# A Mamba-2 block with an MXFP4 feed-forward on eight cores: rebuilding the front and moving the weight quantisation

## The chip, the cores and the metric

The kernel runs on all 8 NeuronCores of one Trainium2 chip. The batch is split over the cores, nothing passes between them, and the time is that of the slowest core, in microseconds of device time. An execution takes 93.48 us (median of three: 94.14, 93.48, 93.40).

## The reference

Per core: 2 sequences of 256 tokens, width 256, so 512 tokens in 4 token tiles of 128. One layer:

```
x = x + mamba2(layernorm(x))                 # W_in -> z (512) | x (512) B (128) C (128) | dt (8 heads)
x = x + ffn(layernorm(x))                    # 256 -> 1024 (gelu) -> 256, both weights quantised in the call

mamba2: xBC = silu(conv4(xBC) + conv_b); dt = softplus(dt_raw + dt_bias); A = -exp(A_log)
        y   = causal decay-weighted sum over (C.B) * exp(segment sums of dt*A) * (dt*x) + D * x
        out = rmsnorm(y * silu(z)) @ W_out
ffn weights, blocks of 32 along K:
        amax = max |w|;  scale = 2^(floor(log2 amax) - 2);  q = nearest of {0,.5,1,1.5,2,3,4,6} * sign;  w' = q * scale
```

The scan over chunks of 32 of the reference is computed as blocks of 128 x 128 tokens, with a running sum of dt*A inside each sequence.

## The kernel before

The program is written out by hand: each engine has its own list of calls, in the order in which it executes them, and every dependence is a semaphore. What a call waits for stands in its helper, so a call that is not ready holds all that is queued behind it on its engine.

**Names.** PE is TensorE, DVE is VectorE, ACT is ScalarE, POOL is GpSimd, SP only issues the transfers. A product "split" in high and low parts is three fp32r products (h*h, h*l, l*h) in place of one fp32 product.

**The front** (to line 931 on PE). SP loads x (two halves), `wx` (weights of dt, B, C, x: 776 KB), `params` and `spread` (per-channel constants; rows of constants broadcast to 128 partitions), `up_raw`, `wz`, `dn_raw`, `wout`. DVE takes the moments, POOL the reciprocal root, DVE normalises, PE transposes. ACT and DVE copy the transposed tiles to SBUF (`xn_t`). B, the first x tile of weights and dt are fp32 products (`in_x_first`, `in_dt`, `in_x(1)`); the four x tiles and four z tiles are split products, whose parts ACT and POOL (weights) and ACT and DVE (`low_xn`) make. Each of the six tiles of xBC goes through `taps` (ACT), two or three `convolve` (DVE, `scalar_tensor_tensor`, 128 x 512), for tiles 0 to 3 a `last_tap` (POOL), and a silu (ACT). The softplus of dt is a chain of small instructions (`dt_in`, `dt_one` on DVE, `softplus` on ACT, `dt_end` on POOL), then `dA_by_row` (DVE), `running_sums` (PE, L700), `cs_by_row` (DVE), `cs_operands` (ACT), `spread_cs` (POOL). `stay_warm(n)` issues n products of the identity with itself whose result nobody reads (L660).

**The chunk stage.** Six blocks (three for each sequence) of decays: `chunk_decay(b)` (PE) -> Exp (ACT) -> `decayed(engine, b)`: `gmat` = decay * (C.B) (128 x 1024; blocks 1 and 4 on POOL, the others on DVE). Then `chunk_y(c)` for four token tiles, `gate` (DVE), `squares` (ACT), `sum_squares` (POOL), `out_proj` and `square_sum` (PE), `mean_square` (DVE), `rstd_gated` (POOL), `residual` (DVE), `residual_bias` (POOL), the second layernorm and `turn_x2`.

**The quantisation** of `up` and `down` (each 128 x 2048) is DVE work that is threaded through all of this: `q_odd` (upper halves of the fp32 words, lowest bit set), `q_amax` (largest magnitude of 32), `q_scales` (three small ones), `q_to_unit`, `q_clamp`, `q_up`, `q_cut`, `q_from_unit`. PE then transposes the bf16 result in four pieces (`turn_weights(0)` to `(3)`, L846; pieces 2 and 3 are of `down`) and ACT copies it out.

## Time and profile before

| what | value |
|---|---|
| median of the runs | 93.48 us (93.40 to 94.14) |
| the profiled execution | 93.09 us; its slowest core (0) spans 91.3 us |
| spans of the eight cores | 87.4 to 91.3 us |
| busy, core 0 | PE 87%, DVE 75%, ACT 53%, POOL 52% |
| moved by the transfers | 5.25 MB |

The span runs from a core's first to its last instruction; the rest of an execution's time (1.79 us here) lies around it. A row of a timeline begins with the start and the busy time; in brackets stands the idle time of the engine before it and what ended it. The start of two neighbours can lie closer than the first one's busy time, as an engine overlaps the end of one with the start of the next. An fp32 product shows as two records, an fp32r product as one.

### The profile page before, as it was taken

To read this page: it belongs to the slowest core of one execution; us is meant where nothing else is said; L and a number is where in the kernel's file an instruction comes from. 1 tells how busy PE (TensorE), PEld (TensorE's weight loads), DVE (VectorE), ACT (ScalarE), POOL (GpSimd) and SP (SyncE) were. 2 spreads that over 40 slices of the span, in tenths; PEclk is the share of its full clock that TensorE was granted. 3 is DMA by queue.
4 is the path that set the end of the run, shared out by engine and by line. 5 is a ranking of instruction groups with operands and counts; after the bars stand their busy time and mean duration, and the time that the engine had idled before them with its cause. 6 is when DMAs were issued, how large, how long until landed. Compare 5 with 4: busy or idle time off the path is not lost.

```text
span 91.3 us, 1545 instructions; the slowest of 8 cores (87.4 to 91.3 us)
## 1 busy us (share of the span) xinstructions
PE 79.9 (87%) x574; PEld 67.9 (74%) x574; DVE 68.3 (75%) x109; ACT 48.3 (53%) x88; POOL 47.2 (52%) x62
## 2 busy tenths in 40 slices
PE   0958999059997999999999999999988998999970
PEld 0957994048885888869676969589867997999960
...
DMA packets 2775, 5.25 MB, mean 57 GB/s; under 512 B 336, under 2 KB 2000, under 8 KB 2512
## 3 DMA queue, kind: packets, MB, share of 16 engines
...
q14 instruction: 3, 0.02, 0.1%
...
## 4 chain that ended last, share of the span: by engine, by line
PE 64%; DMA 15%; DVE 13%; SPq 2%; issue 1%; DVEq 1%
DMA up_raw<-up_q 15%; PE ps_d L820 8%; PE ps_z L807 7%; PE ps_t L660 5%; PE ps_m L775 4%; PE ps_m L890 4%; PE ps_z L793 4%; DVE q_top L1110 4%; DVE xbc L1051 4%; PE ps_z L876 3%; PE ps_z L680 3%; PE ps_m L778 3%; PE ps_z L890 2%; PE ps_t L745 2%; PE ps_s L846 2%; PE ps_m L876 2%
## 5 line engine op out<-in xcount | busy, mean ns | idle before, releaser
L524 ACT ACTIVATE decay<-ps_m 128x512 f32<-128x512 f32 x10 | 5.4, 595 | 7.8 <-PE ps_m L778 4.4
L660 PE MATMUL ps_d<-ident 128*128 128x128 f32 x36 | 6.5, 338 | 2.3 <-POOL ident L424 2.3
L660 PEld LDWEIGHTS ps_t<-ident 128*128 128x128 f32 x50 | 7.2, 202 | 0.8 <-issue 0.2
L820 PE MATMUL ps_d<-wout,yg 128*128 128x256 f32 x32 | 7.8, 385 | 0.1
L660 PEld LDWEIGHTS ps_d<-ident 128*128 128x128 f32 x36 | 6.0, 251 | 2.3 <-POOL ident L424 2.3
L298 POOL TENSOR_TENSOR gmat<-decay,cb_across 128x1024 f32<-128x1024 f32 x2 | 4.7, 2358 | 5.6 <-ACT decay L524 5.6
L283 POOL TENSOR_TENSOR g_l<-g_f,g_h 128x256 fp32r<-128x256 f32 (+1 forms) x3 | 3.0, 1005 | 8.9 <-ACT g_h L577 5.7
L413 POOL TENSOR_TENSOR xbc<-xbc,tap_b 128x506 f32<-128x506 f32 x4 | 4.3, 1083 | 6.2 <-DVE xbc L1051 6.2
L660 PE MATMUL ps_t<-ident 128*128 128x128 f32 x50 | 7.3, 285 | 0.0
L1051 DVE SCALAR_TENSOR_TENSOR xbc<-ps_m,params,xbc 128x510 f32<-128x510 f32 (+2 forms) x9 | 6.5, 732 | 0.0
L820 PEld LDWEIGHTS ps_d<-wout,yg 128*128 128x128 f32 x32 | 5.8, 190 | 0.9 <-issue 0.2
L807 PE MATMUL ps_z<-gmat,xdt 128*64 128x128 f32 x96 | 6.2, 278 | 0.0
L283 DVE TENSOR_TENSOR g_l<-g_f,g_h 128x512 fp32r<-128x512 f32 x6 | 5.1, 852 | 1.0 <-ACT g_h L577 0.9
L807 PEld LDWEIGHTS ps_z<-gmat,xdt 128*64 128x64 f32 x96 | 5.3, 136 | 0.4 <-issue 0.2
L680 PE MATMUL ps_d<-xn_h,wx_h 128*128 128x512 f32 x4 | 2.3, 573 | 3.3 <-DVE xn_l L303 3.3
L377 POOL TENSOR_TENSOR x1b<-x,spread 128x256 f32<-128x256 f32 x4 | 4.9, 1223 | 0.6 <-DVE x L1081 0.6
L369 POOL TENSOR_TENSOR ysq_sum<-ysq 128x256 f32<-128x256 f32 x4 | 3.9, 972 | 1.7 <-ACT ysq L535 1.7
L775 PE MATMUL ps_m<-cs_heads,cs_s 64*128 64x512 f32 x10 | 4.7, 487 | 0.0
L303 POOL TENSOR_TENSOR wx_l<-wx,wx_h 128x512 fp32r<-128x512 f32 x2 | 2.9, 1490 | 3.4 <-ACT wx_h L555 3.4
L360 POOL TENSOR_TENSOR xdt<-x_tok,dt 128x512 f32<-128x512 f32 x3 | 4.1, 1358 | 1.0 <-ACT x_tok L517 1.0
L793 PE MATMUL ps_z<-xbc,diag_d 128*128 128x128 f32 x32 | 4.3, 278 | 0.0
L476 ACT ACTIVATE xbc<-ps_m,params 128x512 f32<-128x512 f32 x4 | 3.1, 770 | 2.4 <-PE ps_m L680 2.4
...
## 6 DMA issues: line engine op xcount, KB each, us to landing
...
wx<-w_x SPq DMA_DIRECT2D x1, 776.0 KB, 7.7
...
spread<-rows SPq DMA_DIRECT2D x1, 136.0 KB, 11.0
```

The source lines that it names most:

```text
L283: engine.tensor_tensor(pair(g_l, s, p)[:, at], g_f[:, p, at], pair(g_h, s, p)[:, at].bitcast(F32), ALU.subtract).then_inc(glo[s][p], 1)
L298: engine.tensor_tensor(heads(gmat[:, j, :]), heads(decay[:, b % 2, :]), c_b.unsqueeze(1).broadcast_to([P, HEADS, P]), ALU.mult).then_inc(g ...
L377: pool.tensor_tensor(x1b[:, c, :], x1[:, c, :], dnb, ALU.add).then_inc(x1b_ok, 1)
L524: last = act.activation(decay[:, b % 2, half * 512:half * 512 + 512], ps[:, :], ACT.Exp)
L660: pe.matmul(bank[:, 0:P], ident[:, :], ident[:, :], start=True, stop=True)
L680: last = pe.matmul(ps, weights(a, k), moving(b, k), start=(k == 0 and i == 0), stop=(k == n - 1 and i == 2))
L775: last = pe.matmul(ps[:, :], cs_s[r, tok(i if i == j else SEQ_TILES)], cs_heads[r, j, half * 512:half * 512 + 512], start=True, stop=i != j)
L793: pe.matmul(ps_y[c % 2][:, tok(m)], diag_d[:, m, :], xbc[:, X_TILE + m, tok(c)], start=(m == 0), stop=False)
L807: last = pe.matmul(ps_y[c % 2][rows, m * P:(m + 1) * P], xdt[:, SEQ_TILES * s + i, h * HEAD:(h + 1) * HEAD], gmat[:, b % len(BLOCKS), h * ...
L820: pe.matmul(ps_out, yg[:, c % 2, k * P:(k + 1) * P], wout[:, k, :], start=(k == 0), stop=(k == KI - 1))
L890: last = pe.matmul(ps_down[s][t], part[:, s, f, tok(t)], wdn[:, f, :], start=(f == 0 and b == 0), stop=(f == KF - 1 and b == 1))
L1051: dve.scalar_tensor_tensor(a[:, :, back:], p[:, :, 0:SEQ - back], cw[:, j, TAPS - 1 - back:TAPS - back], a[:, :, back:], ALU.mult, ALU.add ...
```

## The change

The lists of calls are written anew from the start to the third product of chunks. What changes:

- **Rows by matmul.** `rows` is loaded to one partition (`row_in`); PE multiplies it with a row of ones (`spread_rows`) and ACT copies the 128 x 272 result out of PSUM. The broadcast transfer is gone.
- **Transfers.** `wx` is loaded in two pieces (dt, B and C first), `wz` ahead of `up_raw`.
- **Splits.** B, C and dt also become split products (`in_bc`, `in_dt`); their weights' parts and the low part of the x weights are made on DVE, both parts of z's weights on POOL. The transposed tiles are split straight out of PSUM (no `xn_t`). There are four PSUM banks for the tiles of xBC in place of three.
- **Softplus**: |v|, exp, relu and ln on ACT, the rest on POOL; DVE keeps two additions. `cs_operands` moves from ACT to DVE, one rounding step of the sums goes, tile 3's last tap goes from POOL to DVE.
- **Order of products on PE**: all x tiles, then the running sums, then all z tiles; two `stay_warm` products where there were three (three for five ahead of `skip(0)`).
- **Maxima by a tree**: `q_amax` is five `tensor_tensor` max over bf16 magnitudes (made by `q_abs`, on DVE for `up`, on ACT for `down`) in place of one `tensor_reduce`.
- **Quantisation**: nothing of it but `q_odd(0)` is left ahead of the chunk stage; the rest stands between the chunk stage's DVE calls.

On DVE, at the begin of the chunk stage, up to the first `decayed` (`gmat`), which PE's first `chunk_y` waits for. Before (L1110 is `q_amax`, L1124 `q_to_unit`, L1058 `chunk_in`):

```order
L1051 SCALAR_TENSOR_TENSOR xbc<-ps_d,params,xbc 128x2x253
L1110 TENSOR_REDUCE q_top<-dn_x 128x64
L1124 TENSOR_TENSOR up_c<-up_x,q_unit 128x2048
L1058 TENSOR_TENSOR xdt<-ps_t,dt 128x512
L298 TENSOR_TENSOR gmat<-decay,ps_s 128x1024
L1115 TENSOR_SCALAR q_top<-q_top 128x64
L1118 TENSOR_SCALAR q_unit<-q_top 128x64
L1120 TENSOR_SCALAR q_back<-q_top 128x64
```

and with the change (L1134 `q_odd`, L1086 `chunk_in`, L1138 `q_abs`, L1149 the tree, L1154 to L1159 `q_scales`):

```order
L1134 TENSOR_SCALAR up_x<-up_raw 128x2048
L1086 TENSOR_TENSOR xdt<-ps_t,dt 128x512
L1138 TENSOR_SCALAR up_c<-up_x 128x2048
L1149 TENSOR_TENSOR up_c<-up_c 128x8x128
L1149 TENSOR_TENSOR up_c<-up_c 128x8x64
L1149 TENSOR_TENSOR up_c<-up_c 128x8x32
L1149 TENSOR_TENSOR up_c<-up_c 128x8x16
L1149 TENSOR_TENSOR q_top<-up_c 128x64
L1154 TENSOR_SCALAR q_top<-q_top 128x64
L1157 TENSOR_SCALAR q_unit<-q_top 128x64
L1159 TENSOR_SCALAR q_back<-q_top 128x64
L308 TENSOR_TENSOR gmat<-decay,ps_s 128x1024
```

Nine quantising instructions now stand between `chunk_in` and the first `gmat`, where none did.

Further down on DVE, from the first chunk's gain (`x` is the residual) to `down`'s last step. Before:

```order
L1142 TENSOR_TENSOR up_x<-up_c,q_back 128x2048
L982 BN_STATS stats<-x 128x6
L1071 TENSOR_TENSOR yg<-ps_z,sz 128x512
L986 BN_AGGR mv<-stats 128x2
L1133 TENSOR_SCALAR dn_c<-dn_c 128x2048
L298 TENSOR_TENSOR gmat<-decay,ps_t 128x1024
L1138 TENSOR_SCALAR dn_c<-dn_c 128x2048
L1071 TENSOR_TENSOR yg<-ps_z,sz 128x512
L1076 TENSOR_SCALAR rstd_y<-ps_d 128x1
L994 TENSOR_SCALAR xn<-x,mv,rstd 128x256
L1081 SCALAR_TENSOR_TENSOR x<-ps_d,rstd_y,xin 128x256
L1142 TENSOR_TENSOR dn_x<-dn_c,q_back 128x2048
```

and with the change, from the same place, as many rows:

```order
L1134 TENSOR_SCALAR dn_x<-dn_raw 128x2048
L1000 BN_STATS stats<-x 128x6
L1099 TENSOR_TENSOR yg<-ps_z,sz 128x512
L1004 BN_AGGR mv<-stats 128x2
L1149 TENSOR_TENSOR dn_c<-dn_c 128x2x512
L1149 TENSOR_TENSOR dn_c<-dn_c 128x2x256
L1149 TENSOR_TENSOR dn_c<-dn_c 128x2x128
L1149 TENSOR_TENSOR dn_c<-dn_c 128x2x64
L1149 TENSOR_TENSOR q_top<-dn_c 128x64
L1154 TENSOR_SCALAR q_top<-q_top 128x64
L1157 TENSOR_SCALAR q_unit<-q_top 128x64
L1159 TENSOR_SCALAR q_back<-q_top 128x64
```

`down` is only begun here (L1134, then the tree), where before it was two steps from its end, and its eleven next instructions stand ahead of the last DVE `gmat`.

On POOL, from `diag_d` to the running sums. Before (L413 is `last_tap`, L383 to L388 `dt_end`, L405 `scale_out`):

```order
L353 TENSOR_TENSOR diag_d<-ident,params 128x512
L303 TENSOR_TENSOR wx_l<-wx,wx_h 128x512 x2
L303 TENSOR_TENSOR wz_l<-wz,wz_h 128x512 x2
L413 TENSOR_TENSOR xbc<-xbc,tap_b 128x2x253
L383 TENSOR_TENSOR e_dt<-e_dt 128x32
L385 TENSOR_TENSOR dt<-r_dt,e_dt 128x32
L388 TENSOR_TENSOR dA<-dt,spread 128x32
```

and with the change:

```order
L365 TENSOR_TENSOR diag_d<-ident,params 128x512
L419 CAST wz_h<-wz 128x512
L313 TENSOR_TENSOR wz_l<-wz,wz_h 128x512
L395 TENSOR_TENSOR e_dt<-e_dt,one 128x32
L400 TENSOR_TENSOR e_dt<-e_dt,one 128x32
L402 TENSOR_TENSOR e_dt<-e_dt 128x32
L408 TENSOR_TENSOR e_dt<-e_dt 128x32
L410 TENSOR_TENSOR dt<-r_dt,e_dt 128x32
L413 TENSOR_TENSOR dA<-dt,a_neg 128x32
L419 CAST wz_h<-wz 128x512
L313 TENSOR_TENSOR wz_l<-wz,wz_h 128x512
```

POOL's part of the softplus grows from three to six small instructions and no longer stands behind a `last_tap`; the second half of z's split is held until `dA_by_row` is done.

The core of the diff:

```diff
-SHARED = (0, 1, 2, 3)
+SHARED = (0, 1, 2)
...
+            sp.dma_start(row_in[:, :], rows.unsqueeze(0)).then_inc(ld_rows, 16)
+            sp.dma_start(wx[:, :, 0:E_BC], w_x_v[:, :, 0:E_BC]).then_inc(ld_wbc, 16)
+            sp.dma_start(wx[:, :, E_BC:], w_x_v[:, :, E_BC:]).then_inc(ld_wx, 16)
             sp.dma_start(params[:, :], columns).then_inc(ld_params, 16)
-            sp.dma_start(spread[:, :], rows.partition_broadcast(P)).then_inc(ld_spread, 16)
+            sp.dma_start(wz[:, :, :], w_z.rearrange("(k p) e -> p k e", p=P)).then_inc(ld_wz, 16)
             sp.dma_start(q_raw[0][:, :], up_q).then_inc(ld_q[0], 16)
-            sp.dma_start(wz[:, :, :], w_z.rearrange("(k p) e -> p k e", p=P)).then_inc(ld_wz, 16)
...
+            split_z(0)
+            dt_plus_one()
+            dt_lost()
+            dt_end()
+            pool.wait_ge(cs_ok, 3)
+            split_z(1)
             last_tap(0)
...
             spread_cs(1)
+            scale_out()
             decayed(pool, 1)
...
             chunk_turned(3)
+            q_abs(1)
             chunk_decay(5)
             squares(1)
...
+            def in_bc(s):
+                pe.wait_ge(xnlo, s + 1)
+                pe.wait_ge(wbclo, 1)
+                for j in (B_TILE, C_TILE):
+                    e0 = HEADS + j * P
+                    last = split_products(ps_x[j][:, seq(s)], KD, lambda a, k: wx_p[:, a, k, e0:e0 + P],
+                                          lambda b, k: xn_parts[b][:, k, seq(s)])
...
+            in_bc(0)
+            in_bc(1)
             in_dt(0)
             in_dt(1)
             in_x(2)
+            in_x(3)
             pe.wait_ge(dts, 2)
             stay_warm(2, ps_t0)
+            in_x(4)
+            stay_warm(2, ps_t0)
+            in_x(5)
+            stay_warm(2, ps_t0)
+            running_sums()
+            stay_warm(2, ps_t0)
             in_z(0)
             in_z(1)
+            stay_warm(2, ps_t0)
+            in_z(2)
...
-                dve.tensor_reduce(q_top[:, w, :].rearrange("p (t b) -> p t b", t=(KF, KD)[w]),
-                                  q_blocks(w, "p t b q"), AX.X, ALU.max, apply_absolute_value=True).then_inc(q_step[w], 1)
+                part = q_c[w][:, :].bitcast(BF16).rearrange("p (t q b) -> p t q b", t=t, q=QBLOCK)
+                for level in range(Q_LEVELS):
+                    half = QBLOCK >> (level + 1)
+                    dst = part[:, :, 0:half, :] if half > 1 else q_top[:, w, :].rearrange("p (t q b) -> p t q b", t=t, q=1)
+                    dve.wait_ge(q_step[w], Q_ABS + level)
+                    dve.tensor_tensor(dst, part[:, :, 0:half, :], part[:, :, half:2 * half, :],
+                                      ALU.max).then_inc(q_step[w], 1)
...
+            q_odd(0)
+            chunk_in()
+            q_abs(0)
             q_amax(0)
+            q_scales(0)
+            decayed(dve, 0)
+            q_to_unit(0)
+            q_clamp(0)
+            decayed(dve, 2)
+            gate(0)
```

## Rows read from the trace of the kernel before

**Rows 1.** Span and granted clock of the slowest and the fastest core.
```profile
core 0: 91.3 us, clock 0.979
core 7: 87.4 us, clock 1.000
```

**Rows 2.** Chain that ended last, core 0: start, length in us, what.
```profile
3.28 13.52 DMA up_raw<-up_q
22.75 3.76 DVE q_top L1110
30.86 1.07 PE ps_s L700 x12
32.79 1.39 PE ps_d L680 x6
42.24 0.89 PE ps_z L793 x8
47.93 1.02 PE ps_z L807 x16
69.16 0.45 PE ps_s L846 x8
72.76 1.89 PE ps_m L876 x16
```

**Rows 3.** The same chain on core 7.
```profile
27.00 1.07 PE ps_s L700 x12
```

**Rows 4.** Transfers of core 0: size, us from issue to landing.
```profile
wx<-w_x SPq DMA_DIRECT2D x1, 776.0 KB, 7.7
spread<-rows SPq DMA_DIRECT2D x1, 136.0 KB, 11.0
```

**Rows 5.** Timeline of DVE, core 0: start, busy us, line, operation.
```profile
7.79 0.74 DVE L994 TENSOR_SCALAR xn<-xin,mv,rstd 128x256 f32<-128x256 f32 x2 [0.59 <-POOL rstd L340]
...
18.54 0.68 DVE L303 TENSOR_TENSOR xn_l<-xn_t,xn_h 128x512 fp32r<-128x512 f32 x1
19.14 0.18 DVE L1014 TENSOR_TENSOR v_dt<-ps_t,spread 128x32 f32<-128x32 f32 x1
...
48.09 0.69 DVE L1128 TENSOR_SCALAR up_c<-up_c 128x2048 f16<-128x2048 f16 x1
48.69 1.22 DVE L1124 TENSOR_TENSOR dn_c<-dn_x,q_unit 128x2048 f16<-128x2048 bf16 x1
...
50.43 1.21 DVE L298 TENSOR_TENSOR gmat<-decay,ps_s 128x1024 f32<-128x1024 f32 x1
...
58.97 2.51 DVE L1133 TENSOR_SCALAR dn_c<-dn_c 128x2048 int16<-128x2048 int16 x1
```

**Rows 6.** Timeline of POOL, core 0.
```profile
24.27 0.26 POOL L385 TENSOR_TENSOR dt<-r_dt,e_dt 128x32 f32<-128x32 f32 x1
...
45.43 2.36 POOL L298 TENSOR_TENSOR gmat<-decay,cb_across 128x1024 f32<-128x1024 f32 x1 [5.58 <-ACT decay L524]
48.83 1.99 POOL L360 TENSOR_TENSOR xdt<-x_tok,dt 128x512 f32<-128x512 f32 x1 [1.04 <-ACT x_tok L517]
...
53.39 1.04 POOL L360 TENSOR_TENSOR xdt<-x_tok,dt 128x512 f32<-128x512 f32 x1
...
58.57 2.35 POOL L298 TENSOR_TENSOR gmat<-decay,cb_across 128x1024 f32<-128x1024 f32 x1
```

**Rows 7.** Timeline of PE, core 0.
```profile
19.27 0.79 PE L680 MATMUL ps_d<-xn_h,wx_h 128*128 128x512 f32 x1 [3.34 <-DVE xn_l L303]
```

**Rows 8.** Stretches of core 0: busy by engine, PE clock, DMA share, GB/s.
```profile
19.20:22.80 3.60, 3.53 (x10) 2.89 (x10) 3.53 (x9) 2.93 (x7) 2.52 (x2) 0.53 0.28 102
41.00:60.00 19.00, 19.00 (x158) 14.32 (x156) 18.14 (x22) 10.60 (x20) 11.23 (x8) 1.00 0.01 3
```

**Rows 9.** Groups of core 0: busy us, mean ns, idle before.
```profile
L541 ACT ACTIVATE wdn<-ps_s 128x1024 fp32r<-128x1024 bf16 x2 | 2.1, 1030 | 1.5 <-PE ps_s L846 1.4
L673 PE MATMUL ps_t<-wx,xn_t 128*128 128x8 f32 x16 | 1.9, 246 | 0.0
```

More of the change, by code:

```diff
@@ L72 @@
 LIFT, FP4_TOP, HALF_STEP, STEPS = 2.0**13, 6.0 * 2.0**-14, 0x100, -0x200
-Q_ODD, Q_AMAX, Q_SCALES, Q_UNIT, Q_CLAMP, Q_UP, Q_CUT, Q_DONE = 1, 2, 5, 6, 7, 8, 9, 10
+Q_LEVELS = 5
+Q_ODD, Q_ABS = 1, 2
+Q_AMAX = Q_ABS + Q_LEVELS
+Q_SCALES = Q_AMAX + 3
+Q_UNIT, Q_CLAMP, Q_UP, Q_CUT, Q_DONE = (Q_SCALES + i for i in range(1, 6))
+E_BC = HEADS + 2 * D_STATE
+N_ROWS = 2 * HEADS + D
 def convs(j):
@@ L145, in mamba_ffn_layer @@
         row_keep, row_low, row_s, row_l, row_one = (params[:, i:i + 1] for i in range(params.shape[1] - 5, params.shape[1]))
-        spread = sb("spread", [P, 2 * HEADS + D])
-        dtb, a_neg = (spread[:, i * HEADS:(i + 1) * HEADS] for i in range(2))
+        row_in = sb("row_in", [1, N_ROWS])
+        spread = sb("spread", [P, N_ROWS])
+        dtb = spread[:, 0:HEADS]
         dnb = spread[:, 2 * HEADS:]
+        a_exp_b = sb("a_exp_b", [P, HEADS])
+        a_neg = sb("a_neg", [P, HEADS])
         wout = sb("wout", [P, KI, D])
@@ L669, in turn_tile @@
                 last.then_inc(done, 1)
-            def products(ps, n, weights, moving):
-                for k in range(n):
-                    last = pe.matmul(ps, weights(k), moving(k), start=(k == 0), stop=(k == n - 1))
-                return last
             def split_products(ps, n, weights, moving):
@@ L738, in chunk_turn @@
                     pe.wait_ge(silu, XT)
-                    pe.wait_ge(dts, 1)
+                    pe.wait_ge(dts, 2)
                 elif c == 1:
@@ L1154, in _ @@
                 normalise(0, t, xin)
-            keep_xn(1)
             dve.wait_ge(a_exp, 1)
-            dve.tensor_scalar(a_neg, a_neg, -1.0, None, ALU.mult).then_inc(a_ready, 1)
+            dve.tensor_scalar(a_neg[:, :], a_exp_b[:, :], -1.0, None, ALU.mult).then_inc(a_ready, 1)
+            round_bc()
+            low_bc()
             low_xn(0)
-            q_odd(0)
-            low_xn(1)
-            dt_in()
-            convolve(0, 1)
-            dt_one()
-            convolve(0, 2)
-            q_amax(0)
-            convolve(1, 1)
-            convolve(2, 1)
-            convolve(1, 2)
-            dA_by_row()
-            convolve(2, 2)
-            convolve(3, 1)
-            q_odd(1)
-            convolve(4, 1)
-            convolve(3, 2)
-            cs_by_row()
-            convolve(4, 2)
-            convolve(5, 1)
-            convolve(4, 3)
-            convolve(5, 2)
-            q_scales(0)
-            convolve(5, 3)
-            q_amax(1)
-            q_to_unit(0)
-            chunk_in()
-            decayed(dve, 0)
-            q_scales(1)
-            q_clamp(0)
-            q_to_unit(1)
-            gate(0)
-            decayed(dve, 2)
-            q_clamp(1)
-            q_up(0)
-            decayed(dve, 3)
-            q_cut(0)
-            mean_square(0)
-            residual(0)
-            q_from_unit(0)
+            low_xn(1)
+            low_x(0)
+            low_x(1)
+            convolve(0, 1)
+            convolve(0, 2)
+            dt_in()
+            convolve(1, 1)
+            convolve(1, 2)
+            convolve(2, 1)
+            convolve(2, 2)
+            dA_by_row()
+            convolve(3, 1)
+            convolve(3, 2)
+            convolve(3, 3)
+            cs_by_row()
+            cs_operands()
+            convolve(4, 1)
+            convolve(4, 2)
+            convolve(4, 3)
+            convolve(5, 1)
+            convolve(5, 2)
+            convolve(5, 3)
+            q_odd(0)
+            chunk_in()
+            q_abs(0)
+            q_amax(0)
+            q_scales(0)
[4 more added lines that the diff above has]
+            gate(0)
+            q_up(0)
+            q_cut(0)
+            decayed(dve, 3)
+            mean_square(0)
+            q_from_unit(0)
+            residual(0)
+            q_odd(1)
             moments2(0)
@@ L1201, in _ @@
             aggregate(1, 0)
-            q_up(1)
+            q_amax(1)
+            q_scales(1)
             decayed(dve, 5)
-            q_cut(1)
+            normalise(1, 0, x1)
+            mean_square(1)
+            q_to_unit(1)
+            residual(1)
             gate(2)
-            mean_square(1)
-            normalise(1, 0, x1)
-            residual(1)
-            q_from_unit(1)
             moments2(1)
@@ L1212, in _ @@
             aggregate(1, 1)
-            gate(3)
+            q_clamp(1)
+            q_up(1)
             mean_square(2)
             normalise(1, 1, x1)
+            q_cut(1)
+            gate(3)
             residual(2)
+            q_from_unit(1)
             moments2(2)
```

280 lines of the change are left out of this document (138 added, 142 removed).

## Prediction

> **What bounds the kernel now.** I read the spans of the cores first, then the chain that ended last, then the timelines of the four compute engines around its joints. The cores do the same work, but core 0 takes 91.3 us and core 7 takes 87.4 [rows 1]. The running sums start at 30.86 on core 0 and at 27.00 on core 7 [rows 2, 3]; from there to the end it is 60.4 us on both (91.3 - 30.86, 87.4 - 27.00). So the kernel is two pieces. The second, 60.4 us, is the same everywhere and is PE's: in the chain nearly every piece after the running sums is PE, and between 41 and 60 us PE is busy for 19.00 of 19.00 us, while DVE is not far from it, 18.14 [rows 8]. The first is set by transfers and by DVE: `up_raw` lands 13.52 us after its issue, at 16.8; DVE's next two things are queued behind it, then the 3.76 us maximum, and the last x tiles wait for the taps behind that [rows 2]. PE stands still for 3.34 us for `xn_l` and then runs at a granted clock of 0.53, which is mostly the 1.2 GHz level [rows 7, 8]. Ahead of it ACT and DVE had waited for `spread`, which lands 11.0 us after its issue [rows 4].
>
> **The front with the change.** Nothing waits for `spread` or `up_raw` any more. The last normalise ends at 8.53 [rows 5]. Behind it on DVE: `a_neg` and a rounding of 528 columns (0.5 together; near the two-operand 0.68 for 512 [rows 5], at most that), `low_bc` 0.7, `low_xn(0)` 0.68: PE can begin at 10.35. The first piece of `wx` must be there by 8.6. It is a third of what landed 7.7 us after an issue at 1.8, that is at 9.5 [rows 4]; bounds 5.6 (behind x) and 9.5, which costs 0 to 0.9. I take 0 here and come back to it for the slowest core. The `row_in` transfer and its product stand ahead of the transposes on PE: bounds 0 and 1 us, I take 0.1, as PE has 0.9 us of cover between its warm-up products and the first transpose.
>
> From 10.45 PE has work in one piece: B and C, 24 products of 256 columns at 0.118 each (16 take 1.89 [rows 2]) = 2.8; dt, 16 small ones at 0.06 (16 records in about 0.95, each 0.246 but overlapping [rows 9]) = 1.0, at most 1.9; four x tiles at 1.39 [rows 2] = 5.6; three pairs of warm-up products at 0.44 = 1.3. The running sums come at 21.2. Then 1.07, four z tiles 5.6, C.B 0.67, five pairs 2.2: `chunk_decay(0)` at 30.8, and 1.49 + 0.67 later `skip(0)`, at 33.0. I add 0.5 for seams and for a core whose weights land late: 33.5. Does anything else come later than PE? The dt chain: v_dt 15.4, three ACT and six POOL instructions at about 0.34 from start to start [rows 6] give dA at 18 (19.2 where POOL's first z split, behind a transfer, runs late), `dA_by_row` 20.5 at the latest. POOL's new cast of 512 columns is not in the trace; bounds 0.3 and 1.3 (the two-operand form), I take 0.8, and with 1.3 twice the z weights come 0.5 us late at most. The convolutions end at 28 to 30.4. All are under PE's times; the cover is thinnest there, 0.4 us. In the kernel before `skip(0)` starts at 42.24 [rows 2]. **The front gains 8.7 us.**
>
> **The chunk stage with the change.** I count from `skip(0)` = 0. Before, `chunk_y(0)` starts at 5.7 (47.93), and the first piece of `down`, `turn_weights(2)`, at 26.9 (69.16) [rows 2]; 22.1 us remain from there.
>
> The work on DVE first, whatever it waits for. `chunk_in` can start at 1.4, when PE has turned the tile. From it to the end of `q_from_unit(1)`: eight steps of quantisation for each matrix, at 1.2 (`q_odd`), 0.6 to 0.7 three times (0.69 [rows 5]), 1.13 and 1.3, the small ones 0.45, and the tree: a two-operand bf16 op takes 1.22 for 2048 columns and one of 32 takes 0.18 [rows 5], so 1024, 512, 256, 128 and 64 give 0.69, 0.42, 0.29, 0.23, 0.20, 1.8 in all, where the maximum before took 3.76 [rows 2]. That is 7.85 for each, 15.7 together, less 1.2 for `q_odd(0)`, which is done ahead, plus 0.65 for `q_abs(0)`: 15.1. Four `gmat` at 1.13, `chunk_in` and four gates at 0.6, three residuals at 0.4 and 2.1 for the small steps of the second layernorm add 10.8: 26.0 us. It would end at 27.4: DVE alone is as long as PE's whole stage was (26.9), since the quantisation that ran under the front now runs here. Every wait of DVE now counts.
>
> The waits. In this trace DVE and POOL keep each other off: `q_up` of `down`, 0.69 when alone, took 2.51 from 58.97 on, and its end at 61.48 is 0.6 after the end of the POOL `gmat` (58.57 to 60.92) that ran when it was issued; the other way round POOL's `xdt` takes 1.04, but 1.99 from 48.83, when a bf16 two-operand op of DVE (48.69 to 49.91) was there first [rows 5, 6]. The DVE instructions that have one operand in PSUM (`gmat` 1.21 at 50.43) show none of it. Now apply it. After `chunk_in` (to 2.0) and `q_abs` (2.65) the tree's first level runs to 3.35. POOL's `gmat` of block 1 becomes ready at 3.2, as before (45.43 is 3.2 after 42.24) [rows 6]; it starts at 3.35 and holds up the second level to 5.65. The remaining levels and scales end at 7.3, `decayed(0)` at 8.5: **`chunk_y(0)` starts at 8.5 and not at 5.7, 2.9 us late**, with C.B ending at 5.7 and PE idle. From there PE needs 7.2 us to the first `square_sum` (its pieces as they stand in the chain) and 0.5 for the gate, so `mean_square(0)` is at 16.3. DVE then has 15.3 us of work left, which gives 31.6 with no wait. The waits I find: 0.15 and 0.5 (POOL's root and `xdt` around `q_odd(1)`), 2.0 until ACT has made the magnitudes (2048 columns: 1.88, from 1.03 for 1024 [rows 9] and as much again less the fixed part) and POOL has done block 4, 1.0 against POOL's sum of squares and root inside the second tree, 0.7 for the split of x2, 0.6 for `q_clamp` against POOL, 0.4 around the second root: 5.4, end 37.0. Where every tie falls to DVE's good it is 35.5. I take 36.3, against 26.9. **The chunk stage loses 9.4 us.**
>
> The Trainium skill ("SBUF - State Buffer", section "Who interferes with whom") says that such an instruction of DVE and a reading one of GpSimd exclude each other for their whole length, in the order of issue; by it POOL's `gmat`, waiting since 3.2, goes ahead of the second level, which is the case taken here; by a rule that let DVE's chain through, the stage would end 2.3 us sooner, the second case below. The skill's page "VectorE: DVE Perf Modes" (section "Rules for kernel authors") advises fewer instructions over fused or cheaper ones, which speaks against the tree; by the rows the tree still halves the maximum, and its cost is that it can be interrupted four times.
>
> **The sum.** 33.5 + 36.3 + 22.1 = 91.9, less 0.3 for a wait of PE behind `turn_weights` that a later start hides = 91.6; with the 1.79 us around the span of the profiled execution, 93.4. That execution took 93.09 against a median of 93.48, so 0.4 of either side is no difference; a change under 1% (0.9 us) is what a measurement of this kernel can't tell from none. The forecast is **no change: a front that is 8.7 us shorter, given back on DVE.**
>
> **The ways it could go.**
> - *Given back* (0.38): as above, 92.2 to 94.8 by the bounds of the waits (35.5 to 37.0, `row_in` and the first weights 0 to 1.4). Two thirds of it lie within 1%, a fifth above.
> - *The tree isn't interrupted* (0.27): block 1 comes a little later, or POOL does not get in between two levels. Then `decayed(0)` ends at 6.2, `chunk_y(0)` is 0.6 late in place of 2.9: 91.1. For it: one gap of 0.02 us between two instructions decides. Against: POOL is ready 0.15 us before that gap.
> - *DVE and POOL hardly meet* (0.14): only waits for PE and for ACT's magnitudes remain; of the waits 2.3, 0.5, 1.0, 0.6 and half a microsecond around block 4 go: 88.5. For it: many of my ties are within 0.3 us. Against: 2.51 and 1.99 in the trace.
> - *The clock falls in the new gaps* (0.21), the one on the slower side: PE stands still for 2.8 us ahead of `chunk_y(0)`, for some 2.5 ahead of `chunk_y(3)`, and again ahead of `turn_weights(2)`. After 3.34 us of it, core 0 got a clock of 0.53 for 3.6 us [rows 7, 8], which gives back 1.7 us of PE work. It decides from the point where one of eight cores falls, as the slowest counts; one to two such stretches, partly under DVE's waits: 95.3.
>
> The predicted time is that of the first. The range, 88.0 to 95.8, holds the middle of all four and leaves out 2 in 10: the far ends of the third and the fourth, and what none of them names. Faster by over 1%: the second and third and a little of the first, 0.42. Within 1%: 0.30. Slower: 0.28.
>
> **What would show it.** Right: running sums at 21 to 22 us on all cores, spans of the cores within 1.5 us, no PE gap over 1 us before `chunk_decay(0)`; a level of the first tree that takes over 2 us while POOL's `gmat` runs, and PE idle before `chunk_y(0)`; DVE with hardly any idle time until `turn_weights(2)`, PE waiting for it. Wrong: the second level at 0.4 us; `skip(0)` after 35 us; `turn_weights(2)` less than 33 us after `skip(0)`. If the time is under 91, the waits between DVE and POOL were priced too high; over 95, look at the granted clock.

## The result, and the profile after

The changed kernel takes 100.03 us in the median of 4 runs (99.14 to 100.33), against 93.71 for the kernel before in 4 runs beside it: a ratio of 1.068, with a 95% interval of 1.058 to 1.077. The forecast was 93.4 us, its range ended at 95.8. The profiled execution took 99.14 us, with spans of 96.3 to 97.4 us on the eight cores, where those before went from 87.4 to 91.3 [rows 1].

The page of the slowest core (core 3), its lines of slices and its chain:

```profile
span 97.4 us, 1548 instructions; the slowest of 8 cores (96.3 to 97.4 us)
...
PE   0999999999999999179999997299618998999970
...
DVE  0489779595999469999604869985894055996330
...
PEclk9999999999999999985579999966997599999999
...
PE 47%; issue 15%; DVE 14%; POOL 13%; ACT 4%; DMA 4%; DVEq 1%; POOLq 0%; ACTq 0%
```

PE is nearly always busy until slice 16 (39 us); then come holes at slices 16, 25, 28 and 29, and behind each of them a piece where the granted clock drops to 5, 6 or 7 tenths. The same line of the chain for the kernel before (core 0):

```profile
PE 64%; DMA 15%; DVE 13%; SPq 2%; issue 1%; DVEq 1%
```

PE's share fell from 64% to 47%. DVE holds as much as before (14% for 13%), POOL holds 13% where it was not in the chain, and 15% is "issue", time in which the profile shows no wait.

The timeline of core 3 around the first hole, first DVE, then POOL (start, length; in brackets the idle time before and what ended it):

```profile
34.95 0.69 DVE L1086 TENSOR_TENSOR xdt<-ps_t,dt 128x512 f32<-128x512 f32 x1 [2.28 <-PE ps_t L762]
35.56 0.68 DVE L1138 TENSOR_SCALAR up_c<-up_x 128x2048 int16<-128x2048 int16 x1
36.28 3.78 DVE L1149 TENSOR_TENSOR up_c<-up_c 128x1024 bf16<-128x1024 bf16 x4
...
40.71 1.21 DVE L308 TENSOR_TENSOR gmat<-decay,ps_s 128x1024 f32<-128x1024 f32 x1
```

```profile
36.77 2.41 POOL L308 TENSOR_TENSOR gmat<-decay,cb_across 128x1024 f32<-128x1024 f32 x1 [5.18 <-ACT decay L544]
```

This is the hold-up that was forecast: the four large levels of the tree take 3.78 us where they take 1.74 alone, and the end of `gmat` on DVE releases `chunk_y(0)` 8.56 us after `skip(0)` (forecast 8.5). PE had stood still for 2.71 us. The next rows are the same core's windows behind that hole and behind the second (PE, PEld, DVE, ACT and POOL busy, then the granted clock):

```profile
39.00:42.00 3.00, 0.29 (x5) 0.10 (x3) 2.83 (x9) 0.00 (x0) 0.18 (x1) 1.00 0.00 0
42.00:46.00 4.00, 3.92 (x23) 2.21 (x24) 3.97 (x5) 2.11 (x5) 1.04 (x1) 0.67 0.00 0
46.00:50.00 4.00, 4.00 (x16) 3.64 (x15) 1.94 (x3) 1.73 (x4) 1.73 (x2) 0.50 0.00 0
50.00:54.00 4.00, 4.00 (x42) 3.18 (x42) 1.29 (x2) 1.58 (x3) 1.19 (x1) 0.98 0.01 2
...
63.00:67.00 4.00, 3.73 (x35) 3.43 (x36) 3.11 (x7) 0.63 (x1) 1.50 (x2) 0.60 0.00 0
```

PE is busy for 4.00 of 4.00 us at a clock of 0.50, the 1.2 GHz level, and DVE is idle half the time: for that piece PE is the bound again. `mean_square(0)` comes 19.15 us after `skip(0)`, not 16.3.

A second thing shows at the start. The same two products, the transposes of a tile, on core 0 and on core 1:

```profile
7.30 0.69 PE L683 MATMUL ps_z<-ident,xn 128*128 128x128 f32 x2
7.79 0.63 PE L676 MATMUL ps_d<-ident 128*128 128x128 f32 x2
8.21 0.64 PE L683 MATMUL ps_z<-ident,xn 128*128 128x128 f32 x2
```

```profile
6.67 0.44 PE L683 MATMUL ps_z<-ident,xn 128*128 128x128 f32 x2
6.95 0.39 PE L676 MATMUL ps_d<-ident 128*128 128x128 f32 x2
7.17 0.38 PE L683 MATMUL ps_z<-ident,xn 128*128 128x128 f32 x2
```

From pair to pair it is 0.43 us on core 0 and 0.22 on core 1: TensorE works at half speed there until about 11.5 us, though the granted clock is recorded as 1.00 in every window of these first us. Cores 0, 4, 5 and 7 are of the slow kind; they begin B and C at 11.4 to 11.8, the others at 9.8 to 10.3.

The table has the steps of the sum for every kernel that is told of below, from the timelines of all eight cores. The columns after `skip(0)` count from it; "end" counts from `turn_weights(2)`. "Slow starts" are cores whose pairs take 0.43 us up to the products of B and C (in one case, told below, they begin at 0.22 and slow down on the way). The medians come from rounds in which the kernel before took 93.35 to 93.78 us, so a difference of 0.4 us between two rounds says nothing; the changed kernel was measured in the first round only.

| kernel | slow starts | skip(0) | chunk_y(0) | mean_square(0) | turn_weights(2) | end | median us |
|---|---|---|---|---|---|---|---|
| before | 1 | 38.2-42.1 | 5.78 | 13.06 | 26.9 | 22.2-22.4 | 93.7 |
| forecast | - | 33.5 | 8.5 | 16.3 | 36.3 | 21.8 | 93.4 |
| after | 4 | 33.3-35.4 | 8.55 | 17.5-19.2 | 38.3-39.9 | 22.0-24.8 | 100.03 |
| gaps filled | 3 | 33.0-35.5 | 8.55 | 16.66 | 37.46 | 22.0-22.4 | 96.78 |
| first maximum early | 2 | 32.8-35.2 | 5.78 | 14.5-16.2 | 35.3-37.0 | 22.0-23.9 | 97.55 |
| reductions for trees | 6 | 32.7-35.2 | 7.76 | 15.9-16.8 | 36.1-37.1 | 23.5-24.7 | 97.54 |
| POOL's block later | 5 | 33.1-35.3 | 6.52 | 16.6-18.3 | 37.4-39.0 | 23.7-24.7 | 100.23 |
| gaps filled, early start | 1 | 33.0-35.4 | 8.56 | 16.66 | 37.46 | 22.0-22.4 | 96.17 |
| three repairs | 1 | 32.7-34.7 | 5.78 | 14.55 | 35.35 | 22.0-22.5 | 94.08 |
| new front alone | 6 | 39.0-40.9 | 6.0-6.7 | 13.3-14.0 | 27.1-27.9 | 22.2-22.7 | 92.73 |
| the same with trees | 2 | 40.9-43.2 | 6.5-7.1 | 13.7-14.3 | 27.6-28.2 | 22.2-22.8 | 95.50 |
| spread | 1 | 33.0-34.7 | 5.78 | 13.7 | 30.7-32.4 | 22.0-22.5 | 91.68 |
| spread, better order | 1 | 33.0-34.8 | 5.78 | 13.7 | 29.25 | 22.2-24.1 | 89.84 |

### The profile page after: what moved, and what is told of

The parts are those of the page before. It is cut to its first block, busy times and chain, and to the rows that moved or that the text cites. A ratio compares the mean times of both kernels' runs of the same rounds, so it can differ in the third digit from the quotient of the medians.

```text
span 97.4 us, 1548 instructions; the slowest of 8 cores (96.3 to 97.4 us)
## 1 busy us (share of the span) xinstructions
PE 82.7 (85%) x570; PEld 70.2 (72%) x570; DVE 66.5 (68%) x122; ACT 46.9 (48%) x84; POOL 46.4 (48%) x65
## 4 chain that ended last, share of the span: by engine, by line
PE 47%; issue 15%; DVE 14%; POOL 13%; ACT 4%; DMA 4%; DVEq 1%; POOLq 0%; ACTq 0%
PE ps_m L691 6%; PE ps_z L691 6%; PE ps_t L676 5%; PE ps_m L907 4%; DVE up_c L1149 4%; DMA xin<-x 4%; PE ps_d L837 3%; POOL rstd L352 3%; POOL rstd_y L385 3%; PE ps_z L893 3%; POOL ysq_sum L381 2%; POOL xdt L372 2%; PE ps_z L907 2%; PE ps_t L893 2%; PE ps_m L893 2%
## 5 line engine op out<-in xcount | busy, mean ns | idle before, releaser
L824 PE MATMUL ps_z<-gmat,xdt 128*64 128x128 f32 x96 | 7.4, 312 | 4.5 <-DVE gmat L308 2.7
L837 PE MATMUL ps_d<-wout,yg 128*128 128x256 f32 x32 | 10.4, 484 | 0.0
L824 PEld LDWEIGHTS ps_z<-gmat,xdt 128*64 128x64 f32 x96 | 6.3, 155 | 4.9 <-DVE gmat L308 2.9
L385 POOL TENSOR_TENSOR rstd_y<-rstd_y,minus_half 128x1 f32<-128x1 f32 x4 | 4.5, 1132 | 9.0 <-DVE rstd_y L1104 8.9
L837 PEld LDWEIGHTS ps_d<-wout,yg 128*128 128x128 f32 x32 | 7.7, 254 | 1.3
L691 PE MATMUL ps_m<-xn_h,wx_p 128*128 128x256 f32 (+1 forms) x24 | 6.1, 329 | 0.3 <-DVE xn_l L313 0.3
L676 PEld LDWEIGHTS ps_t<-ident 128*128 128x128 f32 x38 | 5.5, 191 | 0.7 <-issue 0.2
L555 ACT ACTIVATE ysq<-yg 128x512 f32<-128x512 f32 x4 | 2.5, 631 | 6.8 <-DVE yg L1099 6.8
L676 PE MATMUL ps_t<-ident 128*128 128x128 f32 x38 | 5.8, 277 | 0.0
L810 PEld LDWEIGHTS ps_z<-xbc,diag_d 128*128 128x128 f32 x32 | 4.8, 227 | 0.4 <-issue 0.4
## 6 DMA issues: line engine op xcount, KB each, us to landing
wout<-w_out SPq DMA_DIRECT2D x1, 512.0 KB, 13.7
```

What stands on the lines that cost most here:

```text
L385: pool.tensor_tensor(rstd_y[:, c:c + 1], rstd_y[:, c:c + 1], minus_half[:, 0:1], ALU.pow).then_inc(rsy, 1)
L676: pe.matmul(bank[:, 0:P], ident[:, :], ident[:, :], start=True, stop=True)
L691: last = pe.matmul(ps, weights(a, k), moving(b, k), start=(k == 0 and i == 0), stop=(k == n - 1 and i == 2))
L810: pe.matmul(ps_y[c % 2][:, tok(m)], diag_d[:, m, :], xbc[:, X_TILE + m, tok(c)], start=(m == 0), stop=False)
L824: last = pe.matmul(ps_y[c % 2][rows, m * P:(m + 1) * P], xdt[:, SEQ_TILES * s + i, h * HEAD:(h + 1) * HEAD], gmat[:, b % len(BLOCKS), h * ...
L837: pe.matmul(ps_out, yg[:, c % 2, k * P:(k + 1) * P], wout[:, k, :], start=(k == 0), stop=(k == KI - 1))
```

## The experiments

My theory after the result: the hold-up came as forecast, and what lies above the forecast is TensorE at half speed, behind the three holes and at the start. The rivals: DVE's load alone, and the exclusion of DVE and POOL alone. Each kernel is the changed one with the edit shown; the cuts of code leave out declarations and what only moves.

**The gaps filled** (29 products that nobody reads; the added wait keeps them off a PSUM bank that is still read; DVE and POOL unchanged):

```diff
+            stay_warm(9)
             chunk_y(0)
...
+            pe.wait_ge(ex, ALL_BLOCKS)
+            stay_warm(3, ps_m0)
             square_sum(1)
+            stay_warm(7, ps_m0)
             chunk_y(3)
...
+            stay_warm(2, ps_m0)
             turn_x2(1)
+            stay_warm(8, ps_m0)
             turn_weights(2)
```

> The changed kernel with 29 more products of the identity matrix (0.22 us each, results not used) put where TensorE stood still: 9 before chunk_y(0), 3 before square_sum(1), 7 before chunk_y(3), 2 before turn_x2(1), 8 before turn_weights(2). DVE and POOL are not touched. Clock theory (the hold-up of DVE and POOL came as forecast, and the 5.7 us above the forecast come from the three stretches at about 1.2 GHz behind the three gaps): the granted clock stays at 1.00 from 42 to 78 us, mean_square(0) comes 16.3 to 17 us after skip(0) instead of 19.0, out_proj(3) takes 2.0 and not 3.4 us, and the time is 94.0 to 95.5 us. Load theory (DVE's backlog alone makes the loss, the low clock lies under waits for DVE): 99 to 100.5 us, whatever the clock shows.

Measured: 96.78 us, 1.038 of before (1.035 to 1.041): between the two expectations. It is 3.3 us under the changed kernel, or 2.9 if each is taken against the kernel before beside it. Windows of core 5 at the old places of the low clock:

```profile
42.00:46.00 4.00, 3.22 (x31) 2.32 (x29) 3.86 (x9) 1.75 (x4) 0.31 (x1) 1.00 0.00 0
46.00:50.00 4.00, 3.59 (x21) 2.88 (x22) 3.96 (x5) 2.09 (x4) 2.27 (x3) 1.00 0.00 0
63.00:67.00 4.00, 3.36 (x40) 2.82 (x38) 2.92 (x7) 0.90 (x2) 1.96 (x2) 1.00 0.00 0
```

The clock stays at 1.00 on all eight cores, and all show the same 16.66 and 37.46, where the changed kernel had 17.5 to 19.2 and 38.3 to 39.9. DVE's work is the same in both, so the load theory falls. What is left over the forecast stands in the table: 37.46 for 36.3, and a slowest core that starts slow (35.45 + 37.46 + 22.1 = 95.0).

**TensorE started earlier**, on top of the filled gaps:

```diff
+            pe.wait_ge(warm_ok, 1)
+            for _ in range(3):
+                pe.matmul(ps_d[:, 0:P], warm[:, :], warm[:, :], start=True, stop=True)
             pe.wait_ge(const_step, 9)
             stay_warm(WARM_UP)
...
+            dve.memset(warm[:, :], 1.0).then_inc(warm_ok, 1)
```

The `memset` is DVE's first instruction, the three products stand ahead of the eight warm-up products.

> The kernel of the run before with the filled gaps (96.78 us), and besides it TensorE begins 1.4 us earlier: three products of a buffer of ones that DVE writes first thing, ahead of the eight warm-up products that wait for the identity matrix. In the traces so far half of the cores run the transposes at 0.43 us a pair until 11.5 us (the others at 0.22 from 6.7 on) and begin the products of B and C at 11.4 to 11.9 instead of 9.5 to 10.3. Start theory (the 1.7 to 2.0 us of the slowest core are that slow start, and an earlier start of TensorE ends it): no core begins B and C after 10.4 us, spans of the cores within 1 us, 94.6 to 95.4 us. Rival (which cores start slow has nothing to do with when TensorE begins): still cores at 11.4 to 11.9, 96.3 to 97.2.

Measured: 96.17 us, 1.030 (1.022 to 1.037), just under the rival's band. Seven cores begin B and C by 10.6 and end at 92.4 to 93.6 us; core 7 begins at 11.74 and ends at 94.9. So one slow core keeps 1.3 us of the gain. But core 7 is late in another way:

```profile
7.52 0.44 PE L685 MATMUL ps_z<-ident,xn 128*128 128x128 f32 x2 [0.63 <-DVE xn L1023]
7.79 0.39 PE L678 MATMUL ps_d<-ident 128*128 128x128 f32 x2
...
8.85 0.69 PE L685 MATMUL ps_z<-ident,xn 128*128 128x128 f32 x2 [0.23 <-DVE xn L1023]
9.32 0.63 PE L678 MATMUL ps_d<-ident 128*128 128x128 f32 x2
```

Its first pairs run at full speed, and then it falls back to half speed; this time the record shows it, with a granted clock of 0.69 from 8 to 10 us and 0.50 from 10 to 12. With the early start the profiles show 1 slow core of 8 each time (five kernels), without it, and with the new front, 4, 3, 2, 6, 5, 6, 2 and 1. The counts speak for the early start, from one profile of each kernel; the intervals of the two kernels overlap, so a gain in time is not shown.

**The first maximum early:**

```diff
             q_odd(0)
-            chunk_in()
             q_abs(0)
             q_amax(0)
             q_scales(0)
+            chunk_in()
```

> The changed kernel with the first matrix's magnitudes, maximum and scales (q_abs, q_amax, q_scales of up) moved ahead of chunk_in on DVE, where it was idle for 2.28 us and POOL has nothing to do. Clock theory: block 1 on POOL meets no level of the tree, chunk_y(0) starts at 39.4 and not at 42.0, without a gap of over 0.5 us; the clock stays at 1.00 until the gap before chunk_y(3), so mean_square(0) comes 5.3 us earlier; turn_weights(2) at 68 and not 73.3, the last two low stretches stay: 93.5 to 95.5 us. Exclusion theory (only the meeting of DVE and POOL costs, the clock does not matter): 2.6 us less than the changed kernel, 97.0 to 97.8 us. Load theory (DVE has too much work wherever it stands): 98.5 to 100.

Measured: 97.55 us, 1.045 (1.040 to 1.051), above the clock theory's band and inside that of the exclusion theory. `chunk_y(0)` is at 5.78, as in the kernel before, but `mean_square(0)` gained only 2.1 us (14.55, from 16.66 at full clock): POOL's block 1 now held `q_to_unit(0)`, 2.34 us where it is 1.22 alone, and PE waited for `gate(0)`. Core 3, DVE then PE:

```profile
38.47 2.34 DVE L1163 TENSOR_TENSOR up_c<-up_x,q_unit 128x2048 f16<-128x2048 bf16 x1
...
44.04 1.77 PE L810 MATMUL ps_z<-xbc,diag_d 128*128 128x128 f32 x8 [1.23 <-DVE yg L1099]
```

This wait is 1.2 us on all eight cores. On four of them the clock fell behind it, and `mean_square(0)` is at 16.2 there. So the exclusion theory's number came, but not its claim that the clock does not matter, which the filled gaps refute: here low stretches stayed behind the later gaps on all eight cores, and little more than the hold-up's share was saved.

**POOL's block 1 later:**

```diff
             scale_out()
+            pool.wait_ge(q_step[0], Q_SCALES)
             decayed(pool, 1)
```

> The changed kernel with one wait more: POOL starts block 1 of gmat only when the first matrix's scales are made, so that it can't run between two levels of the first tree. Nothing else moves. Clock theory: the second level takes 0.4 us and not 2.5, decayed(0) starts at 38.6 and chunk_y(0) at 39.8, the first gap is 0.5 to 0.8 us and the clock stays at 1.00 behind it; later stretches stay: 94.0 to 96 us. Exclusion theory without the clock: 2.1 us less, 97.5 to 98.3 us. If POOL's block only holds up the next two-operand step (q_to_unit) and that matters as much: 99 to 100 us.

Measured: 100.23 us, 1.075 (1.071 to 1.078): 0.2 us above the third band, and as long as the changed kernel (1.068, 1.058 to 1.077). DVE, then POOL, on core 3:

```profile
37.56 1.74 DVE L1150 TENSOR_TENSOR up_c<-up_c 128x1024 bf16<-128x1024 bf16 x4
...
39.95 1.21 DVE L308 TENSOR_TENSOR gmat<-decay,ps_s 128x1024 f32<-128x1024 f32 x1
41.09 2.48 DVE L1164 TENSOR_TENSOR up_c<-up_x,q_unit 128x2048 f16<-128x2048 bf16 x1
43.60 1.42 DVE L1168 TENSOR_SCALAR up_c<-up_c 128x2048 f16<-128x2048 f16 x1
```

```profile
40.12 2.36 POOL L308 TENSOR_TENSOR gmat<-decay,cb_across 128x1024 f32<-128x1024 f32 x1 [7.24 <-DVE q_back L1160]
42.91 1.55 POOL L372 TENSOR_TENSOR xdt<-x_tok,dt 128x512 f32<-128x512 f32 x1 [0.43 <-ACT x_tok L538]
```

The tree runs through and `chunk_y(0)` comes 2.0 us earlier. Then `q_to_unit(0)` is held until POOL's block ends at 42.48, so that it takes 2.48 us for 1.22, and the clamp is held by the next POOL step, 1.42 us for 0.69: on the cores whose clock held, `mean_square(0)` is at 16.6, where it was at full clock (16.66). This is the mechanism of the third expectation: moved by itself, the meeting goes on to the next step of the same kind. PE has its hole (2.4 us, ahead of `skip(2)`) all the same.

**Reductions for the trees:** one `tensor_reduce` with absolute value for each matrix, no `q_abs` (for `down` it was ACT's, for `up` DVE's).

```diff
-            q_abs(1)
...
-            q_abs(0)
...
-                for level in range(Q_LEVELS):
...
+                dve.wait_ge(q_step[w], Q_ODD)
+                dve.tensor_reduce(q_top[:, w, :].rearrange("p (t b) -> p t b", t=(KF, KD)[w]),
+                                  q_blocks(w, "p t b q"), AX.X, ALU.max, apply_absolute_value=True).then_inc(q_step[w], 1)
```

> The changed kernel with the tree of maxima undone: one reduction with absolute value of 2048 elements for each matrix (3.76 us in the kernel before) at the same places, no pass for the magnitudes on either engine. Clock theory: the reduction cannot be cut into by POOL; it ends 3.8 us after chunk_in, where the tree with the hold-up ended after 5.2; so chunk_y(0) starts 0.5 to 1 us earlier, the first gap is 1.7 to 2.2 us, and whether the clock falls behind it decides between 95.5 to 97 (it stays) and 98.5 to 100 us (it falls). Theory that the tree is worth its 1.9 us per matrix where DVE is the bound: 102 to 104 us.

Measured: 97.54 us, 1.045 (1.041 to 1.050), 2.5 us under the changed kernel (2.1 if each is taken against the kernel before beside it), though six of its cores start slow. It lies between the two bands of the clock theory: the clock fell behind the first gap on four cores and held on four. On core 1 it held until PE's last wait ahead of `turn_weights(2)`, which is at 36.12 there, against 37.46 with trees at full clock. The tree costs time here.

**Three repairs together:** first maximum early, gaps filled (4 products ahead of `skip(2)` in place of the 9 ahead of `chunk_y(0)`), early start.

> The changed kernel with three repairs together: the first maximum ahead of chunk_in, the gaps of TensorE filled (4 products ahead of skip(2) in place of 9 ahead of chunk_y(0)), TensorE's earlier start. If the terms add up as they were measured one by one (skip(0) at 33.4 to 33.8 on all cores, mean_square(0) 14.55 later, turn_weights(2) 35.3 after skip(0), 22.1 to the end): 92.3 to 93.2 us, the time of the kernel before. If they overlap: 93.5 to 95.

Measured: 94.08 us, 1.002 (0.996 to 1.007). The time is in the band that I had for terms that overlap, but they don't: the terms after `skip(0)` add up on every core (14.53 to 14.55, 35.33 to 35.37, 22.0 to 22.5). What misses is `skip(0)`, since one core of the profile again started slow: 34.73 + 35.36 + 22.0 = 92.1, against 90.1 to 91.7 on the others.

**The new front alone,** the quantisation where it stood before the change, as reductions.

> The new front alone: the quantisation stands on DVE where it stood in the kernel before (the first maximum, q_odd of down and the second maximum among the convolutions, as one reduction each), everything else of the change is kept. Theory that the front's gain was given away by putting all quantisation behind chunk_in: DVE, which stands idle for 4.2 us between 17 and 35 us, takes in part of the 10.3 us of work; skip(0) at 36 to 38, from there 27 to 28 us to turn_weights(2) with no low clock, 22.2 to the end: 86.5 to 90 us. Rival (DVE has the same work to do ahead of turn_weights(2) wherever it stands, and is the bound all along): 94 to 97 us.

Measured: 92.73 us, 0.996 (0.992 to 0.999). The stage is back at 27.1 to 27.9, but both theories missed: `skip(0)` comes at 39.0 to 40.9. The first maximum stands ahead of `cs_by_row`, everything of DVE behind it is late, and PE waits for 4.0 us ahead of `chunk_decay(0)` on every core. The shorter front needs DVE as much as the stage does.

**The same with trees** at the places of the reductions.

> The run with the new front alone (92.73 us), its two reductions replaced by magnitudes and tree on DVE at the same places; there DVE is the bound of the front (skip(0) at 39.0 to 40.9). If the tree is worth what its length says (2.5 us for magnitudes and tree against 3.65 to 3.76): skip(0) and chunk_y(0) together 2 us earlier, 90.3 to 91.2 us. If POOL's last taps, its cs_heads and its block 1 cut into both trees: 92.3 to 94 us, no gain or a loss.

Measured: 95.50 us, 1.021 (1.013 to 1.030), above both bands. The first maximum here, and POOL beside it; then the same step of the kernel with reductions (core 0 of each):

```profile
19.99 0.69 DVE L1133 TENSOR_SCALAR up_c<-up_x 128x2048 int16<-128x2048 int16 x1
20.71 4.51 DVE L1144 TENSOR_TENSOR up_c<-up_c 128x1024 bf16<-128x1024 bf16 x4
25.26 0.97 DVE L1144 TENSOR_TENSOR q_top<-up_c 128x64 bf16<-128x64 bf16 x1
```

```profile
20.14 1.00 POOL L419 CAST wz_h<-wz 128x512 fp32r<-128x512 f32 x1 [1.19 <-DVE dA_rows L1053]
21.22 1.60 POOL L313 TENSOR_TENSOR wz_l<-wz,wz_h 128x512 fp32r<-128x512 f32 x1
22.78 3.39 POOL L435 TENSOR_TENSOR xbc<-xbc,tap_b 128x506 f32<-128x506 f32 x3
```

```profile
21.49 3.90 DVE L1132 TENSOR_REDUCE q_top<-up_x 128x64 f32<-128x2048 bf16 x1
25.29 2.32 DVE L1073 SCALAR_TENSOR_TENSOR xbc<-ps_t,params,xbc 128x510 f32<-128x510 f32 x3
```

Magnitudes and tree take 6.2 us beside a busy POOL (2.7 alone, in the run with POOL's block later), the reduction 3.9 beside the same work. These 2.3 us are most of the 2.8 between the two kernels. That the tree halves the maximum, as the prediction had it, leaves out the magnitudes and holds only while POOL is quiet: with them it is 2.7 us for 3.6 to 3.9 even then.

**Spread:** early start; `q_odd(0)` where DVE waited for the running sums, tree, scales and `q_odd(1)` ahead of `chunk_in`, the second maximum as a reduction right behind `decayed(0)`, the other steps of `down` earlier too.

```diff
             convolve(3, 3)
+            q_odd(0)
             cs_by_row()
...
-            q_odd(0)
-            chunk_in()
             q_abs(0)
             q_amax(0)
             q_scales(0)
+            q_odd(1)
+            chunk_in()
             decayed(dve, 0)
+            q_amax_reduce(1)
+            gate(0)
```

> The new front with TensorE's earlier start; the first tree, its scales and both q_odd where DVE is idle ahead of chunk_in (POOL has nothing to do there), the second maximum as one reduction beside POOL's block 1, the other steps as early as DVE is free. If DVE's idle time is what was wasted: skip(0) at 33.5 to 34.5, turn_weights(2) 27.5 to 29 us later, no gap of TensorE over 1.5 us in between, 85.5 to 88.5 us. If POOL and DVE meet as often as before, 3 us more: 88.5 to 91. If DVE's work is the bound wherever it stands: 94 or more.

Measured: 91.68 us, 0.980 (0.969 to 0.991), above the first two bands. Core 5, DVE then POOL then PE:

```profile
38.05 3.65 DVE L1154 TENSOR_REDUCE q_top<-dn_x 128x64 bf16<-128x2048 bf16 x1
...
50.58 3.13 DVE L1186 TENSOR_TENSOR up_x<-up_c,q_back 128x2048 bf16<-128x2048 f16 x1
```

```profile
36.68 2.37 POOL L310 TENSOR_TENSOR gmat<-decay,cb_across 128x1024 f32<-128x1024 f32 x1 [4.47 <-ACT decay L546]
...
50.27 2.35 POOL L310 TENSOR_TENSOR gmat<-decay,cb_across 128x1024 f32<-128x1024 f32 x1
```

```profile
53.81 0.69 PE L860 MATMUL ps_s<-ident_b,up_x 128*128 128x128 bf16 x8 [2.51 <-issue]
54.29 3.59 PE L834 MATMUL ps_d<-wout,yg 128*128 128x256 f32 x8
```

The reduction starts in the middle of POOL's block 1, and both have their full speed. `q_from_unit(0)` meets block 4 and takes 3.13 us for 1.2; PE waits 2.5 us for it and then runs `out_proj(1)` at half speed, 3.59 us for 1.9. The wait is the same on all eight cores; on core 6 the clock holds, and `turn_weights(2)` is at 30.70 there, on the seven others at 32.05 to 32.39.

**The better order:** `decayed(5)` and `gate(2)`, which read PSUM, ahead of `q_from_unit(0)`, and on PE `turn_weights(0)` behind `square_sum(1)`. The steps of `down` from `q_to_unit(1)` on stand one or two places later than in the spread kernel.

> The spread kernel (91.68 us) with two things put elsewhere: block 5 of gmat and gate(2) go ahead of q_from_unit(0) on DVE, so that this step no longer waits beside POOL's block 4 (it took 3.13 us there and 1.2 elsewhere), and TensorE turns the first weights after square_sum(1), not before out_proj(1), where it stood still for 2.5 us and then ran out_proj(1) at half speed (3.6 us). Theory (that meeting and the low clock behind it are what is left of the loss): no gap of TensorE over 1.5 us, clock 1.00, turn_weights(2) 28 to 29 us after skip(0) and not 32.4, 87.5 to 88.7 us. Rival (the meetings of DVE and POOL only move on to the next two-operand step, as they did when POOL's block 1 was put later): 90 to 92 us.

Measured: 89.84 us, 0.962 (0.954 to 0.969): faster than both kernels, by 3.5 and 10.2 us. It is 1.1 us above my band and just under the rival's; the forecast of no gap over 1.5 us and a clock of 1.00 missed. `q_from_unit(0)` takes 1.26 us, `turn_weights(2)` is at 29.25. One gap of 2.28 us is left, the same on all cores; six cores fall to half speed behind it and two don't. Core 0, and core 2:

```profile
62.30 0.41 PE L680 MATMUL ps_t<-ident,xn 128*128 128x128 f32 x2 [2.28 <-DVE xn L1012]
62.54 0.61 PE L860 MATMUL ps_s<-ident_b,dn_x 128*128 128x128 bf16 x8
63.22 3.65 PE L834 MATMUL ps_d<-wout,yg 128*128 128x256 f32 x8
```

```profile
62.11 0.41 PE L680 MATMUL ps_t<-ident,xn 128*128 128x128 f32 x2 [2.28 <-DVE xn L1012]
62.36 0.61 PE L860 MATMUL ps_s<-ident_b,dn_x 128*128 128x128 bf16 x8
63.03 1.97 PE L834 MATMUL ps_d<-wout,yg 128*128 128x256 f32 x8
```

The two cores need 22.25 us from there to the end, the six 23.9 to 24.1. This is the cleanest price of one such stretch: 1.8 us.

**The last gap filled,** with and without the early start, one beside the other.

> The best kernel so far (89.84 us) with 8 products of the identity matrix in TensorE's last long gap (2.28 us ahead of turn_x2(1)), behind which six of eight cores ran out_proj(3) at half speed (3.65 us). Clock theory: out_proj(3) at 2.0 us and 22.2 us from turn_weights(2) to the end on all cores in place of 24.0: 87.8 to 88.5 us. Rival (the half-speed product lies under waits for the layernorm's small steps): 89.3 to 90.2.

> The same kernel as the one beside it, without TensorE's earlier start: no buffer of ones, no three products ahead of the identity matrix. Start theory: three or more of eight cores run the transposes at 0.43 us a pair and begin B and C after 11.3 us, where with the earlier start it was one of eight; the slowest core is 1 to 1.8 us longer in runs where no core started slow before, in the median 0.5 to 1.5 us slower than the kernel beside it. Rival: as many slow cores with and without it, the same time within 0.4 us.

Inconclusive in time. In 11 of the 12 executions two to six cores, always in pairs, ran at a mean clock near 0.84 (spans of 93 to 96 us), as in only one execution of all the kernels above; the one execution without it took 88.43 us, inside the clock theory's band. On the six other cores of each profile the gap is filled and `out_proj(3)` takes 1.97 us, so the step itself came as expected. These cores end at 84.6 to 86.3 us with the early start and at 85.0 to 86.8 without it, and both have one slow start. So the early start was not shown to matter, and filling the last gap was not shown to be a gain: whether the fuller TensorE itself brings the pairs down was not tried.

## Why the prediction was wrong

**The front: right on half of the cores.** Running sums at 21.5 to 22.0 (forecast 21.2) and `skip(0)` at 33.3 to 33.9 (33.5) on four cores; 23.1 to 23.5 and 34.9 to 35.4 on the four slow starts. The 0.5 us that I had added for seams and "for a core whose weights land late" was the wrong thing at the wrong size: PE goes from the transposes to B and C without a wait there, so the weights came in time; TensorE's own speed made it late, by 1.4 to 1.9 us. The trace of before had it on core 5, under the transfers, where I had read cores 0 and 7; with a front that PE paces, nothing covers it, and one core in eight is enough. What decides which core starts slow stays open.

**The hold-up: right.** The second level 2.48 us, `chunk_y(0)` at 8.55 for 8.5. By the Trainium skill ("SBUF — State Buffer", section "Who interferes with whom") such instructions exclude each other in the order of issue. The traces agree: beside a POOL block of 2.4 us that had begun first, the second level took 2.48 us for 0.4, `q_to_unit(0)` 2.34 and 2.48 for 1.22, `q_from_unit(0)` 3.13 for 1.2. The second case, that the tree isn't interrupted, fell.

**The stage's DVE work: 1.2 us short.** At full clock `mean_square(0)` is at 16.66 for 16.3 and `turn_weights(2)` at 37.46 for 36.3. The 20.8 us between the two are what my sum with all its waits gave (37.0 - 16.3 = 20.7); the 0.7 us that I had then taken off, for ties that fall to DVE's good, did not come. So the waits were priced about right and the discount was not. Whether the tree was a good exchange is another matter: with the reduction in its place `turn_weights(2)` comes 1.3 us earlier. For chained DVE operations the Trainium skill's page "VectorE: DVE Perf Modes" (section "Rules for kernel authors") advises to keep their number down, which I had set aside; the two pairs of kernels with trees and reductions agree in sign, with POOL busy beside the tree.

**The clock: the step that failed.** I had it as a rival of its own (0.21), with one or two stretches that would give 95.3 us. The sum that gave 93.4 us put it at nothing. It was not a rival to the first case but its consequence: the same hold-up and DVE's backlog make the holes, which I had listed nearly as they came (2.8 us ahead of `chunk_y(0)`, measured 2.71; some 2.5 ahead of `chunk_y(3)`, measured 1.75; one ahead of `turn_weights(2)`, measured 2.26), and with them filled the low clock is gone on all eight cores. It was also priced too low: 1.9 us for one or two stretches, where core 3 has three, the first nearly 7 us long. Core 3 pays 39.90 - 37.46 = 2.4 us before `turn_weights(2)` and 24.08 - 22.1 = 2.0 behind it. On its span the account is closed: 91.6 forecast, -0.1 front, +1.2 stage at full clock, +2.4 and +2.0 clock, +0.3 for the wait that I had let vanish from the tail, 97.4. Of the time, filling the gaps gives back 3.3 us and not 4.4, since the slowest core is then one of the slow starts. The two terms I missed hide each other in part, as only the worst core counts.

**What would have shown it.** "Over 95, look at the granted clock" led to the cause. Of the signs of being right, the level over 2 us beside POOL's `gmat` and PE idle ahead of `chunk_y(0)` came; running sums at 21 to 22 us on all cores did not, nor did a DVE with hardly any idle time, as it waits 2.11 us for `mean_square(0)` even at full clock.
